# When the weight loads are issued, in a retention and mixture-of-experts block on 8 cores

## What was changed

The four small transfers of ScalarE, their tile, their semaphore and the wait for them at the end are left out. SyncE waits for `second` to land before it issues `gates`, and for `third` before it issues `ups` and `downs`.

```diff
     act="""
-        touch sqrt_table.0 take_w.0 take_w.1 take_v.0.0 x_eps.0 take_v_ps x_shift.0 take_v.0.1 x_spread_act.1 take_v.1.0
+        sqrt_table.0 take_w.0 take_w.1 take_v.0.0 x_eps.0 take_v_ps x_shift.0 take_v.0.1 x_spread_act.1 take_v.1.0
...
-        early = sb("early", [P // 8, 4 * 4])
...
             load("first", first[:, :], first_in)
             load("second", second[:, :], second_in)
             load("third", third[:, :], third_in)
+            sp.wait_ge(sems["ld_second"], 16)
             load("gates", g_in[:, :], gates)
+            sp.wait_ge(sems["ld_third"], 16)
             load("ups", u_in[:, :], ups)
             load("downs", w_down[:, :], downs)
...
-            sp.wait_ge(sems["touched"], 4 * 16)
...
-            def touch():
-
-                for i, src in enumerate((third_in, gates, ups, downs)):
-                    rows = src.rearrange("(a eighth) c -> a eighth c", eighth=8)
-                    act.dma_start(early[:, i * 4:i * 4 + 4], rows[:, i, 0:4]).then_inc(sems["touched"], 16)
-
```

More of the change, by code:

```diff
@@ L280, in build @@
                 "y_root", "ln2_root", "y2_root", "y_recip", "ln2_recip", "y2_recip", "y_rstd", "ln2_rstd", "y2_rstd",
-                "high_act", "high_dve", "touched")
+                "high_act", "high_dve")
         LOADS = ("first", "second", "third", "gates", "ups", "downs")
@@ L764, in silu @@
                 activate(sil[n][:, :], bank_gate[(b * UNITS + n) % 2][:, 0:N], ACT.Silu).then_inc(sems["sil_done"], 1)
-            run(dict(touch=touch, sqrt_table=sqrt_table, silu_table=silu_table, take_w=take_w, take_qt=take_qt, take_inter=take_inter, take_k=take_k, take_v=take_v,
+            run(dict(sqrt_table=sqrt_table, silu_table=silu_table, take_w=take_w, take_qt=take_qt, take_inter=take_inter, take_k=take_k, take_v=take_v,
                      x_shift=x_shift, x_spread_act=x_spread_act, x_eps=x_eps,
```

## The program it belongs to

```python
def retention(x):                       # x: (16, 256, 128), 16 heads of 8
    Q, K, V = x @ WQ, x @ WK, x @ WV    # per head
    Q, K = xpos_rotate(Q), xpos_rotate(K)
    R = ((Q @ K.T) * decay_mask) @ V    # per head, causal
    return group_norm(R, gamma, beta, 16) @ WO

def moe(x):                             # 16 experts of 64, top 2, one shared expert of 128
    logits = x @ router_w.T
    combine = scatter(softmax(top2(logits + router_bias)))
    hidden = silu(x @ gate_proj[k]) * (x @ up_proj[k])      # for every expert k
    out = sum_k(combine[k] * (hidden @ down_proj[k]))
    return out + (silu(x @ sh_gate.T) * (x @ sh_up.T)) @ sh_down.T

x = x + layernorm(retention(layernorm(x)))
x = x + layernorm(moe(layernorm(x)))
```

## Baseline

| | us |
|---|---|
| time, median of 3 runs (57.6 to 58.81) | 57.92 |
| the profiled execution's own time | 58.19 |
| span of its slowest core, core 4 | 56.2 |
| spans of cores 0 to 7 | 55.7, 55.9, 55.3, 55.6, 56.2, 54.9, 54.7, 55.2 |
| PE busy (TensorE) | 47.9 (85%) |
| DVE busy (VectorE) | 37.6 (67%) |
| POOL busy (GpSimd) | 37.3 (66%) |
| ACT busy (ScalarE) | 32.4 (58%) |
| chain that ended last | PE 52%, DVE 22%, DMA 13% |

### Its profile

One profiled execution on the slowest core, in us unless ns is written; L12 is line 12 of the kernel. 1 busy time (PEld: TensorE's weight loads), 2 busy tenths in 40 slices (PEclk: granted clock), 3 DMA queues, 4 the chain that ended last, 5 costly groups with the idle time before them and its releaser, 6 DMA issues.

```text
span 56.2 us, 1156 instructions; the slowest of 8 cores (54.7 to 56.2 us)
## 1 busy us (share of the span) xinstructions
PE 47.9 (85%) x318; PEld 40.9 (73%) x318; DVE 37.6 (67%) x129; ACT 32.4 (58%) x104; POOL 37.3 (66%) x64
## 2 busy tenths in 40 slices
PE   1999997999869969396999999999999999999200
PEld 1997977384353533376899998999999999999100
DVE  0357867999999999998955773575023186655940
ACT  0191072219964749946998968759568447491400
POOL 5879219946899999069108599855997679681000
PEclk9999999999999999999999999999999999999995
DMA  0699899930000000000000000000000000000202
GB/s 0 131 349 149 254 252 283 331 125 0 0 0 0 6 12 0 0 6 0 0 0 0 0 0 0 6 12 0 0 0 0 0 0 0 0 0 0 85 15 93
DMA packets 1286, 2.96 MB, mean 53 GB/s; under 512 B 256, under 2 KB 512, under 8 KB 1280
## 3 DMA queue, kind: packets, MB, share of 16 engines
q1 hardware_dynamic: 1152, 2.89, 18.1%
q10 hardware_dynamic: 128, 0.00, 0.1%
HBM read 2.63 MB, written 0.26 MB: 52 GB/s over the span
## 4 chain that ended last, share of the span: by engine, by line
PE 52%; DVE 22%; DMA 13%; issue 5%; SPq 1%; DVEq 1%; ACT 1%; ACTq 0%
DMA third<-in_third 13%; PE state L596 7%; DVE ret_sb L882 4%; PE state L585 4%; DVE qs L868 4%; PE state L528 4%; PE state L529 4%; PE state L530 4%; PE bank_v L596 4%; PE state L471 2%; DVE bank_v L882 2%; PE bank_q L528 2%; PE bank_k L528 2%; PE bank_k L530 2%; PE bank_q L530 2%
## 5 line engine op out<-in xcount | busy, mean ns | idle before, releaser
L778 POOL TENSOR_TENSOR kv<-qk,v 128x512 f32<-128x512 f32 x7 | 7.3, 1066 | 2.3 <-ACT v L657 2.2
L758 ACT ACTIVATE cbc<-state 128x256 f32<-128x256 f32 x16 | 6.1, 382 | 4.5 <-PE state L585 4.4
L471 PE MATMUL state<-kv,upto_now 128*128 128x512 f32 x16 | 7.9, 601 | 0.3 <-POOL kv L778 0.3
L1135 POOL TENSOR_TENSOR part<-sil,cbc 128x256 f32<-128x256 f32 x8 | 5.8, 734 | 1.7 <-ACT cbc L758 1.6
L1135 POOL TENSOR_TENSOR hid<-part,cbc 128x256 f32<-128x256 f32 x8 | 5.7, 732 | 0.4 <-ACT cbc L758 0.2
L596 PE MATMUL state<-w_down,hid 128*128 128x128 f32 x36 | 5.9, 275 | 0.0
L976 DVE TENSOR_TENSOR hid<-state,part 128x256 f32<-128x256 f32 x8 | 3.4, 422 | 3.4 <-POOL part L1135 1.5
L528 PE MATMUL state<-xm_hi,w_up 128*128 128x256 f32 x18 | 5.7, 314 | 0.0
L868 DVE TENSOR_TENSOR qs<-state,qk 128x512 f32<-128x512 f32 x8 | 5.4, 675 | 0.0
L585 PE MATMUL state<-comb_t,sel 128*128 128x256 f32 x16 | 5.3, 333 | 0.0
L420 PE MATMUL state<-zeros 128*128 128x128 f32 x18 | 4.1, 397 | 1.2 <-POOL zeros L1014 1.2
(11 more groups left out here) (191 smaller groups left out, 149.1 us busy)
## 6 DMA issues: line engine op xcount, KB each, us to landing
g_in<-in_gates SPq DMA_DIRECT2D x1, 584.0 KB, 8.0
u_in<-in_ups SPq DMA_DIRECT2D x1, 576.0 KB, 8.9
w_down<-in_downs SPq DMA_DIRECT2D x1, 576.0 KB, 9.9
third<-in_third SPq DMA_DIRECT2D x1, 320.0 KB, 7.0
second<-in_second SPq DMA_DIRECT2D x1, 257.0 KB, 3.0
first<-in_first SPq DMA_DIRECT2D x1, 256.0 KB, 2.8
result<-x SPq DMA_DIRECT2D x2, 128.0 KB, 2.0
early<-in_third ACTq DMA_DIRECT2D x1, 0.2 KB, 2.5
```

Of the source, the lines that this page charges most:

```text
L471: mm(state[r][:, half(h)], upto_now[:, :], kv[b][r][h][:, :], start=True, stop=True).then_inc(sems["pre_ps"], 1)
L778: return engine.tensor_tensor(kv[b][r][h][:, :].rearrange("p (h v u) -> p h v u", v=DH, u=DH), k.unsqueeze(2).broadcast_to([P, HH, DH, DH] ...
L1135: tt(dst[:, :], other[:, :], cbc[n - 1][:, :], ALU.mult).then_inc(weight_used(b, n)[0], 1)
```

## Measured

Slower: a run takes 1.2% more time than it did.

The changed kernel is slower: 58.65 us median against 58.00 us for the kernel before, 12 runs each. The ratio of the times is 1.0121, with a 95% interval of 1.0082 to 1.0161. That is 0.7 us more, where 0.8 us less had been forecast.

A forecast was written before the change was run, and what follows sets the result against it. The prediction took input transfers to set the early order of work, with VectorE then busy nearly without a break. One term, 0.8 us of VectorE wait, gave 57.92 - 0.8 = 57.1 us, range 56.2 to 58.1.

The forecast's parts named there:

- ScalarE's earlier start buys nothing: At the kernel's start, ScalarE beginning sooner was to gain nothing, since its first copy waits for TensorE.
- The gain of 0.8 us: Before TensorE's second-block projection, third landing near 6 to 7 us was to remove about 0.8 us of core 4's VectorE wait.
- the second load would come at 4.3 us on all cores: Early input loads: second was to land near 4.3 us everywhere, not 5.23 as on core 0, gaining core 0 about as much.
- The strongest way to the other side: Before the group-norm squares: ups lands at 15 us, ScalarE stands in program order, time 59.2 us; slower by over 2% had 0.13.
- The load of ups was forecast at 12 to 13 us: Before ScalarE turns to ups: issued about 4 us later, it was to land at 12 to 13 us, just in time.
- missing early reads made the loads slow: Part of the slower case: the small transfers had made first reads of those inputs quicker; ups then lands at 15 us.

## Looking back

### Why the prediction was wrong

The forecast was 57.1 us, 56.2 to 58.1, and the time was 58.65.

**The main cause of the outcome is the position of work in ScalarE's instruction list.** Leaving out the four small transfers makes the list four instructions shorter. At one place, the first root of block 1's group norm at 25 us, ScalarE then starts 0.68 us after VectorE's reduction began and not 0.37, on all eight cores. The step is on the path: from this root to its end a core takes 30.2 to 30.3 us on average in every kernel that was run, so the 0.3 us reaches the end. With only the small transfers left out the kernel took 58.33 us (four runs), a ratio of 1.0153 to the kernel before, interval 1.0060 to 1.0246; with four empty one-column activations in their place 57.73 us, 1.0002. The changed kernel with the same four activations took 57.74 us, 1.0017, against 1.0121 without. Another number of empty instructions, or another place for them, was not tried.

That ScalarE's supply of instructions is what delays the root is argued from the trace and not isolated: a packet of 0.01 MB on the instruction queue comes within a microsecond behind the same place in the list, at 22.0 to 24.5 us with the longer list and at 25.0 to 27.5 with the shorter. With the shorter list it starts 0.6 to 1.0 us after the delayed root has started, so the root did not wait for what this packet brings. The Trainium skill, on the page "Runtime: NRT & Kernel Launch", section "Instruction fetch mechanics", says that an engine's instructions are refilled in blocks and calls the cost of crossing one mostly hidden. The trace has such packets and agrees that nothing shows at this place with the longer list; with the shorter one 0.3 us shows there, and if a crossing is the cause, that is its price right behind a wait.

**The step "ScalarE's earlier start buys nothing" was right for the start of the kernel and wrong for what comes behind.** It judged the removed transfers by the 1.9 us that they take at the start of ScalarE, when ScalarE waits for TensorE anyway. It put the rest of their removal at nothing and never asked what a shorter list does further on; there it cost 0.3 us.

**The gain of 0.8 us, the only term of the sum, was mis-sized; 0.2 to 0.3 us came.** The forecast took the profiled core's late third load, 8.76 us, for the rule, with 0.8 us to be had. Over the eight cores third landed at 7.3 us on average before, and only that core waited for it. With the waits the average was 7.1 us in the changed kernel and 6.4 to 6.8 in four other kernels with them: half a microsecond earlier, mostly before it is wanted. TensorE's projection of block 1, which needs it, started at 8.2 us before and at 7.9 to 8.0 in all kernels with the waits, but at 8.0 also with only the small transfers left out.

**That the second load would come at 4.3 us on all cores was wrong.** It landed at 4.8 us on average before (4.3 to 5.4) and at 4.7 after (4.2 to 5.3). Loads queued behind it had not delayed it by anything that shows. The Trainium skill, on the page "DMA: Bandwidth & Descriptors", section "Queues, rings and completion order", says that each DMA engine takes the descriptors of one queue in order; the trace agrees for the second load, which is the same with and without the waits, while the third landed half a microsecond earlier in most kernels with less queued behind it.

**The strongest way to the other side was seen, and its mechanism was there, but it is less than half of the loss.** The load of ups was forecast at 12 to 13 us, or 15 at worst, with ScalarE standing still for it. It landed at 13.4 on average and at 14.4 to 14.7 on three cores, where ScalarE stood 1.5 to 1.8 us. But the kernel with the waits and the small transfers took the same time as before (57.57 us, ratio 0.9998), though ScalarE stood 1.44 us for ups on one core, and taking the stall away on top of the four empty activations gained nothing that can be measured. The mean span of the cores divides the loss: 55.3 us before, 55.66 with only the small transfers left out, 55.95 with the waits as well. So the position costs 0.3 to 0.4 us and the waits beside the shorter list about 0.3. With the four empty activations in place of the transfers the waits cost 0.06 (55.26 to 55.32). Why they cost less there stays open: ScalarE stood 0.15 us for ups on average over the cores, against 0.65 in the changed kernel, but these runs were on another chip, and the changed kernel was on a third (the mean spans of the kernel before, 55.30 and 55.32, are of the first two). That missing early reads made the loads slow isn't borne out: ups landed at 12.9 us on average with them and the waits, and at 12.7 with the empty activations and the waits.

### What to carry to other kernels

Adding or dropping a few instructions on an engine shifts everything behind them in its list, and a delay that was hidden while the engine was ahead can come to stand right behind a wait. Before a gain or loss of half a per cent is put down to what the instructions do, put in as many that do nothing, and compare the start of each step of the engine with that of the other kernel, core by core: here a constant shift that began at one instruction, 12 us behind the last load, was not the loads. And read a wait for a transfer on all cores before it is counted as a gain, as the slowest core of one execution shows the worst draw.

### What the runs showed of the hardware that was not expected

A place in ScalarE's list costs 0.31 us when it falls right behind a wait that has just been met (0.68 against 0.37 us, the same on all eight cores of three kernels) and nothing that shows when it falls four instructions earlier in the work. By the order of the list it is then behind the activation that takes the variance of x1, whose 0.40 us could cover it; that this is what hides it was not tried. Holding 1.2 MB (ups and downs) back until a 320 KB load had landed, and another 0.6 MB (gates) until the load before it had, brought its landing forward by only 0.2 to 0.9 us of about 5.6. The slices of the page after show the DMA engines 0.9 busy at 320 GB/s from 2.8 to 4.3 us, and 0.8 busy at 107 from 4.3 to 5.7, when gates has just been issued: nearly as busy, for a third of the bytes. The cause wasn't looked for.
